# A graph layer's edge loop recast in one-step form with 64-row windows and paced gathers, and a setup that turns raw x

## The edit

Setup: x is turned raw by TensorE as its pieces land; the mean is taken out through the weights (each column less its mean), and 1/std is applied where the products are read from PSUM. The third block is gone: its maxima across partitions are made by TensorE, its index work moves into the product block. Edge loop: windows are 64 nodes, two of them side by side in one PSUM bank (partitions 0-63 and 64-127); the stages of one edge tile (scores, maxima, messages, sums, stores) all run in its own step; the one-hots of a step are made two groups at a time from a row kept in PSUM; the exponentials are written twice, to PSUM for the messages and to the ring for the sums. The chunks of linear-attention context run behind the chain. Lags of the node stages go from 6 to 9 down to 5 to 8. GpSimd's gathers of group 1 wait for the second feed-forward product, of group 2 for the turned scores and of group 3 for the turned maxima, each of an earlier stage.

```diff
+WIN = 64
+NB = GI // 2
-LAG_MERGE, LAG_SUM, LAG_FF1, LAG_FF2 = 6, 7, 8, 9
+LAG_MERGE, LAG_SUM, LAG_FF1, LAG_OUT = 5, 6, 7, 8
...
+                def turn_pair(p):
+                    if p >= 2:
+                        pe.wait_ge(S("xnT_kept"), p - 1)
+                    n = min(2, NT - 2 * p)
+                    pe.wait_ge(S(f"x{(2 * p + n - 1) // XC}_in"), 16)
+                    pe.wait_ge(S(f"x{2 * p // XC}_in"), 16)
+                    for j in range(n):
+                        for t in range(CT):
+                            mm = T.transpose(bank[p % 2][:, (j * CT + t) * P:(j * CT + t + 1) * P],
+                                             big[:, 2 * p + j, t * P:(t + 1) * P], ident[:, :])
...
-        with nc.Block() as block:
-            @block.gpsimd
-            def _(pool):
-                pool.partition_all_reduce(cmax, rmax, P, RMAX).then_inc(S("cmax_made"), 1)
-                pool.wait_ge(S("order_checked"), 1)
...
-                        made, used = number(pool, k + 1), None
+                        made, used, pace = number(pool, k + 1), None, None
                         if not known_below(k, 2):
-                            used = number(pool, GI * (k - 2) + g + 1)
+                            used = number(pool, NB * (k - 2) + g // 2 + 1)
+                        if g == 1 and not known_below(k, LAG_FF1 + 2):
+                            pace = ("ff2_done", number(pool, k - LAG_FF1 - 1))
+                        if g >= 2 and not known_below(k, 1):
+                            pace = (("scores_turned", "max_turned")[g - 2], number(pool, k))
                         pool.wait_ge(S("idx_made"), 2)
                         if g == 0:
                             pool.wait_ge(S("idx_made"), made)
+                        if pace is not None:
+                            pool.wait_ge(S(pace[0]), pace[1])
                         if used is not None:
                             pool.wait_ge(S("sums_done"), used)
                         gather(pool, u, g)
...
-                def edge_hot(k, g):
-                    if not known_below(k, 1):
-                        dve.wait_ge(S("sums_done"), GI * (k - 1) + g + 1)
-                    tiles = slice(g * TG, (g + 1) * TG)
-                    V.tensor_tensor(hot[:, tiles, :], iota_row[:, :].unsqueeze(1).to_broadcast([P, TG, P]),
...
+                    for n in range(NB):
+                        if not known_below(k, 1):
+                            dve.wait_ge(S("sums_done"), NB * (k - 1) + n + 1)
+                        tiles = slice(n * 2 * TG, (n + 1) * 2 * TG)
+                        V.tensor_tensor(hot[:, tiles, :], iota_ps.unsqueeze(1).to_broadcast([P, 2 * TG, WIN]),
...
-                        V.tensor_tensor(feats, feats, rows[:, :, C:C + HEADS].unsqueeze(3)
+                        V.tensor_tensor(feats, feats, ex[:, g * TG:(g + 1) * TG, :].unsqueeze(3)
                                         .to_broadcast([P, TG, HEADS, HD]), ALU.mult).then_inc(S("scaled"), 1)
...
-                steps(dve, [CONTEXT_A(context), WINDOWS(messages), SUM(products), EDGES(scores), MERGE(merge_weights), FF1(normed),
-                            MERGE(merge), EDGES(maxima), CONTEXT_B(context), EDGES(edge_hots), FF2(outputs), EDGES(differences),
-                            (0, NI - 1, hots_ahead), SUM(sums), FOLD(fold),
...
+                steps(dve, [EDGES(target_scores), EDGES(edge_hots), EDGES(scores), OUT(outputs),
+                            SUM(products), EDGES(maxima), EDGES(differences), MERGE(merge_weights), EDGES(messages), AHEAD(hots_ahead),
+                            CONTEXT(context), SUM(sums), MERGE(merge), SUM(normed), FOLD(fold), SEARCH(search)])
...
-                            mm = T.matmul(bank[2 + g % 2][:, 0:SW], hot[:, g * TG + j, :], ring[:, q, 0:SW],
+                        for c in range(2):
+                            q = (2 * n + c) * TG + j
+                            mm = T.matmul(bank[2 + n][c * WIN:(c + 1) * WIN, 0:SW], hot[:, q, :], ring[:, u * TI + q, 0:SW],
...
-                steps(pe, [CONTEXT_A(context), EDGES(scores), WINDOWS(first_sums), MERGE(mixer), WINDOWS(other_sums), EDGES(turn_scores),
-                           CONTEXT_B(context), FF2(ff2), FF1(turn_normed), EDGES(turn_maxima), SUM(project), FF1(ff1), FOLD(fold),
...
+                scores(0, 0)
+                steps(pe, [EDGES(turn_scores), FF1(first_ff1), EDGES(turn_maxima), SUM(project), FF1(other_ff1),
+                           EDGES(first_sums), EDGES(other_sums), AHEAD(scores_ahead), CONTEXT(context), FF1(ff2),
+                           FOLD(fold), MERGE(mixer), SUM(turn_normed), SEARCH(search)])
```

More of the change, by code:

```diff
@@ L117, in gps_layer @@
         ring = sb("ring", [P, 2 * TI, RW])
-        hot = sb("hot", [P, TI, P])
-        hotT = sb("hotT", [P, IE], BF16)
+        hot = sb("hot", [P, TI, WIN])
+        lists = sb("lists", [P, 2, NB * GE], BF16)
         ident = sb("ident", [P, P])
@@ L202, in gps_layer, with chain @@
         T = nc.tensor
-        def chain(eng, name):
-            count = [0]
+        def chain(eng, name, start=0):
+            count = [start]
             def then(ins):
@@ L300, in _ @@
                 settle()
-                then(pool.tensor_scalar(viol, t, float(P), None, ALU.is_ge))
+                then(pool.tensor_scalar(viol, t, float(WIN), None, ALU.is_ge))
                 settle()
@@ L332, in _, with stats @@
                 settle()
[L333 to L348, removed]
+                then(V.tensor_tensor(iota_win[:, :], iota_win[:, :], iota_col[:, :], ALU.add))
+                def stats(n):
                     dve.wait_ge(S(f"x{n}_in"), 16)
@@ new lines, in maximum, with split_targets @@
+                def maximum(i):
+                    dve.wait_ge(S("keys_kept"), i + 1)
+                    if not known_below(i, 1):
+                        dve.wait_ge(S("key_max"), i)
+                    V.tensor_tensor(rmax, rmax, big[:, bass.ds(i, 1), :].rearrange("p a c -> p (a c)"),
+                                    ALU.max).then_inc(S("key_max"), 1)
+                def split_targets(n):
+                    lo, hi = TARGETS[n], TARGETS[n + 1]
+                    dve.wait_ge(S("adst_made"), hi)
+                    for s in range(3):
+                        part = adst_p[:, lo:hi, s * HEADS:(s + 1) * HEADS]
+                        V.tensor_copy(part, adst_s[:, lo:hi, :]).then_inc(S("adst_split"), 1)
+                        if s < 2:
+                            dve.wait_ge(S("adst_split"), 3 * n + s + 1)
+                            then(V.tensor_tensor(adst_s[:, lo:hi, :], adst_s[:, lo:hi, :], part, ALU.subtract))
+                            settle()
@@ new lines, in _ @@
+                sweep(dve, STOPS[1], STOPS[2], 0, 0, evacuate)
+                split_targets(0)
+                dve.wait_ge(S("lists_turned"), 6)
+                V.tensor_scalar(br_f, br_f, LOWEST, None, ALU.mult).then_inc(S("breaks_made"), 1)
+                sweep(dve, STOPS[2], STOPS[3], 0, 0, evacuate)
+                dve.wait_ge(S("lists_made"), 3)
+                then(V.tensor_reduce(bad[0:NI, 0:1], rises, AX_X, ALU.add))
+                then(V.tensor_reduce(bad[0:1, 1:2], g_viol, AX_X, ALU.add))
@@ new lines, in _ @@
+                settle()
+                V.tensor_tensor(bad[:, 2:3], bad[:, 0:1], bad[:, 1:2], ALU.add).then_inc(S("order_checked"), 1)
+                sweep(dve, STOPS[3], STOPS[4], 0, 0, evacuate)
+                dve.wait_ge(S("max_across"), 1)
+                then(V.tensor_scalar(bad[0:1, 0:1], bank[1][0:1, 0:1], 1.0, None, ALU.min))
+                settle()
+                V.tensor_copy(bad_i[:, :], bad[0:1, 0:1]).then_inc(S("bad_made"), 1)
+                dve.wait_ge(S("lists_copied"), 6)
@@ new lines, in _ @@
+                for u in range(2):
+                    V.tensor_copy(idx[:, u, :], srcT[:, u, :]).then_inc(S("idx_made"), 1)
+                dve.wait_ge(S("weights_in"), n_weights)
+                then(V.tensor_scalar(wproj_s[:, :, :], wproj_s[:, :, :], 0.5, None, ALU.mult))
+                then(V.tensor_scalar(hbg2[:, :], hbg2[:, :], 0.5, None, ALU.mult))
+                then(V.tensor_scalar(prow[:, :], prow[:, :], 0.5, None, ALU.add))
+                sweep(dve, STOPS[4], TARGETS[2], 0, 0, evacuate)
@@ new lines, in _ @@
+                split_targets(1)
+                sweep(dve, TARGETS[2], NT, 0, 0, evacuate)
+                split_targets(2)
+                maximum(NT - 1)
+                dve.wait_ge(S("max_across"), 2)
+                then(V.tensor_reduce(mg[:, 1, 2:2 + CT], bank[0][:, 0:C].rearrange("p (t n) -> p t n", t=CT), AX_X, ALU.max))
+                settle()
+                for t in range(CT):
+                    V.tensor_scalar(sc[:, 0, t * P:(t + 1) * P], ones[:, :], mg[:, 1, 2 + t:3 + t], None, ALU.mult
+                                    ).then_inc(S("max_spread"), 1)
@@ L419, in _, with keep_pair @@
+                dve.wait_ge(S("max_across"), 3)
```

(112 more changed lines are left out.)

659 lines of the change are left out of this document (338 added, 321 removed).

## What the kernel has to compute

```python
xn = layernorm(x)
# graph attention, 4 heads of 64
h = xn @ W;  a_src, a_dst = per-head sums of h * att_src, h * att_dst
e = leaky_relu(a_src[src] + a_dst[dst], 0.2)
ex = exp(e - segment_max(e, dst)[dst])
gnn = sigmoid(segment_sum(ex * h[src], dst) / segment_sum(ex, dst) + bias)
# linear attention, 8 heads of 32, with a gate
q, k, v = xn @ Wqkv;  k = softmax(k, over nodes);  ctx = k^T v per head
gate = sigmoid(gelu((xn * ln_g + ln_b) @ Wg1 + bg1) @ Wg2 + bg2)
x = x + gnn + ((q @ ctx) * gate) @ Wproj + bproj
# feed-forward (256 -> 1024 -> 256) on the 3124 nodes of largest routing weight
x2 = layernorm(x);  w = x2 @ wr + br
y = (gelu(x2 @ w1 + b1) @ w2 + b2) * w        # for the selected nodes, else 0
out = x + x2 + y
```

## Baseline

| | before |
|---|---|
| runs | 1858.18, 1878.3, 1884.57 us (median 1878.3) |
| profiled execution's span | 1851.8 us |
| TensorE matmul busy | 1287.7 us (70%) |
| VectorE busy | 1143.7 us (62%) |
| ScalarE busy | 581.1 us (31%) |
| GpSimd busy | 1051.5 us (57%) |
| DMA, mean | 129 GB/s, 238.78 MB |

### One profiled run, no edit

How to read it: one execution, slowest core, us unless ns; L and a number is a source line. 1 busy time by engine, 2 the same in 40 slices (tenths; PEclk the granted TensorE clock), 3 DMA queues, 4 the chain that set the end, 5 groups by cost and what they waited for, 6 DMA issues and landing times. The chain is left out here.

```text
span 1851.8 us, 29244 instructions
## 1 busy us (share of the span) xinstructions
PE 1287.7 (70%) x6983; PEld 1075.4 (58%) x6983; DVE 1143.7 (62%) x2878; ACT 581.1 (31%) x1399; POOL 1051.5 (57%) x872
## 2 busy tenths in 40 slices
PE   1896267645677786777588678776877778777962
PEld 1675146534566675665577566665766657666851
DVE  8786247546566565665566666565765657657647
ACT  2343233201233232332233233332333323334540
POOL 4000627677757677666666667677666767667000
PEclk9998678876788888888798888888888888888985
DMA  9455546454444444444454445444444444444104
GB/s 276 143 191 143 120 119 174 129 135 130 125 128 123 128 135 124 126 119 130 107 135 131 114 128 133 128 130 126 132 117 130 126 128 132 114 133 124 50 1 139
DMA packets 191732, 238.78 MB, mean 129 GB/s; under 512 B 63595, under 2 KB 156331, under 8 KB 191583
## 3 DMA queue, kind: packets, MB, share of 16 engines
q0 software_dynamic: 39936, 110.81, 24.0%
q1 hardware_dynamic: 151751, 127.46, 23.2%
HBM read 179.75 MB, written 58.41 MB: 129 GB/s over the span
## 5 line engine op out<-in xcount | busy, mean ns | idle before, releaser
L615 POOL DMA_INDIRECT ring<-feat_d,idx x832 | 1025.8, 1233 | 488.8 <-issue 260.1
L1488 PE MATMUL bank<-ring,hot 128*128 128x265 f32 x1664 | 425.7, 409 | 56.7 <-issue 47.1
L1488 PEld LDWEIGHTS bank<-ring,hot 128*128 128x128 f32 x1664 | 319.5, 198 | 127.2 <-issue 67.9
L1095 DVE TENSOR_TENSOR_SCAN forth<-brk,bank 16x512 f32<-16x512 f32 x52 | 62.8, 1207 | 380.9 <-remote 352.7
L1517 PEld LDWEIGHTS bank<-late,w_s 128*128 128x128 f32 x1568 | 241.2, 242 | 17.9 <-ACT late L1348 7.5
L1324 ACT ACTIVATE wout<-bank 128x265 f32<-128x265 f32 x208 | 78.2, 387 | 534.3 <-remote 405.1
L1124 DVE TENSOR_TENSOR ring<-ring 128x1024 f32<-128x1024 f32 x208 | 240.4, 1218 | 5.6 <-issue 5.6
L1517 PE MATMUL bank<-late,w_s 128*128 128x128 f32 x1568 | 236.6, 323 | 7.7 <-ACT late L1348 7.7
L1456 PE MATMUL bank<-ident,srow 16*128 16x16 f32 x208 | 32.7, 271 | 287.1 <-issue 170.1
L1456 PEld LDWEIGHTS bank<-ident,srow 16*128 16x128 f32 x208 | 28.7, 207 | 300.3 <-issue 300.3
L1468 PE MATMUL bank<-w_s,hT 128*128 128x256 f32 x784 | 187.6, 392 | 7.2 <-ACT hT L1355 3.6
(11 more groups left out here) (226 smaller groups left out, 1753.7 us busy)
## 6 DMA issues: line engine op xcount, KB each, us to landing
parts_d<-wout SPq DMA_DIRECT2D x208, 132.5 KB
dlb<-dloc_d SPq DMA_DIRECT2D x52, 512.0 KB
ring<-feat_d,idx POOLq DMA_INDIRECT x832
parts_d<-hot SPq DMA_DIRECT2D x50, 265.0 KB, 2.7
parts<-parts_d SPq DMA_DIRECT2D x49, 265.0 KB
xs<-in_x SPq DMA_DIRECT2D x74, 128.0 KB
feat_d<-parts SPq DMA_DIRECT2D x49, 130.0 KB, 2.6
big<-in_x SPq DMA_DIRECT2D x7, 896.0 KB, 11.1
```

Of the source, the lines that this page charges most:

```text
L615: pool.indirect_dma_start(out=ring[:, u * TI + q, 0:AW], out_offset=None, in_=feat_d, in_offset=bass.IndirectOffsetOnAxis(ap=idx[:, u, q:q ...
L1095: V.tensor_tensor_scan(forth[:, :], brk[:, 0:GE], bk_t[0:TI, :], LOWEST, ALU.add, ALU.max).then_inc(S("forth_made"), 1)
L1488: mm = T.matmul(bank[2 + g % 2][:, 0:SW], hot[:, g * TG + j, :], ring[:, q, 0:SW], start=(j == 0), stop=(j == TG - 1))
```

## Expected

The edge loop was taken as bound by GpSimd's gathers, 24.1 us a step plus some wait. 1878 less 160 (loop), 25 (setup) and 12 (tail) gave 1681, put at 1670 us; 8 times in 10 between 1585 and 1780.

## Timing with the edit

Change in run time: -8.5%.

The changed kernel took 1717.7 us, median of 4 runs (1706.15 to 1725.19), against 1878.4 us before (1858.18 to 1884.57): ratio 0.9149, 95% interval 0.9073 to 0.9224. The profiled execution after has a span of 1717.1 us.

What follows compares the result with a forecast made beforehand.

Steps and rivals of the forecast that it cites:

- faster: Whole kernel: faster than before by over 2%, chance 0.92; within 2% 0.05, slower 0.03.
- bind only when VectorE or TensorE lags: GpSimd's three added waits in the edge loop: release points lie within one step of the ideal order; no separate size.
- the strongest way to a slower kernel: Edge loop: GpSimd waits for the step's own chain, next rows land late; 29 us a step, 1880 us; slower 0.03.
- The limit of the loop: Edge loop: 25.5 us a step expected, limited by GpSimd's 24.1 us (16 x 1.50) plus some wait.
- the other 4.5 us a step: Edge loop: GpSimd's waits on rows landed, index copies and window sums of two tiles back; ceiling 234 us over 52 steps.
- the term of the loop: Edge loop: 52 steps, each 3.1 us shorter, 160 us gained.
- a slot of the gathers' ring coming free half a step sooner: Two-slot ring in the edge loop: one-step scores, maxima, messages and sums free a slot about half a step sooner.
- The setup: Ahead of the loop: turning raw x while it loads and dropping the third block save an estimated 25 us.
- the tail: After the loop: loses one step of lag, about 12 us; the output stage stays.
- the two halves of 64 columns might overlap: Window sums on TensorE: if the column halves overlap, the sums (88.2 us, 8.4 a step) fall too.

## Review

### Why the prediction was right, and where its steps failed

The prediction was 1670 us with a range of 1585 to 1780; the measured 1717.7 us lies in it, and "faster" was right. The gain was 161 us where 208 us were forecast. Three of its steps were wrong, and the largest single cause of the gain was not among its reasons: that the time fell into the range is in part luck.

The main cause of the gain in the loop was missed. It is the three waits that the change adds to GpSimd's gathers (for the second feed-forward product, the turned scores and the turned maxima). While GpSimd issues gathers one behind the other, most of TensorE's completion signals do not reach the other engines; they come together 2 to 3 us after the run ends. Of the signals whose matmuls ended beside the fourth or a later gather of such a row, 82 to 98% were over 1 us late, of those with no gather under way 0 to 5%. In the changed order without the waits, 16 gathers ran in one piece in every step, the signals were silent for 18.9 us in each, and the kernel took 2226.8 us, 504.5 us more than with them. The same three waits added to the kernel before, and nothing else, took it from 1889.6 to 1810.4 us, about half of the whole gain; there the signal of the turned target scores came 4.7 us after their matmuls in place of 7.7. The prediction said that the waits "bind only when VectorE or TensorE lags" and took them as the strongest way to a slower kernel. In fact GpSimd pauses two or three times a step after the change, mostly for 2 to 3 us, and it is the absence of the waits that makes the kernel slower. They do not end the late signals: a signal of TensorE came 2.5 us late in the mean after the change and 1.8 us before (500 to 1400 us).

The limit of the loop was wrong. The prediction took 24.1 us a step as what GpSimd alone needs, from 1233 ns a gather and 0.27 us between two, and forecast 25.5 us. But 1233 ns was an average over gathers of several kinds: 54 that met VectorE's one-hots took 3.90 us, 108 that met its messages 1.42 us, the other 670 took 0.99. After the change they take 0.95 to 1.0 us, and GpSimd needs 16 x 1.25 = 20.0 us.

For the messages the second operand's place is the reason: in PSUM 0.95 us, put back into SBUF 1.35 us. Before the change, the lengthened gathers that started during a message ended 0.83 us after that instruction did. The Trainium skill, on the page SBUF — State Buffer, section "SBUF: two separate sides", says that VectorE and GpSimd share one pair of ports as an exclusive lock, and that a VectorE instruction with two SBUF inputs, against a GpSimd operation that reads SBUF, keeps it for the whole instruction; the 0.83 us behind the instruction's end agree.

For the gathers of 4 us the reason is not shown: with the one-hots reading SBUF again they did not come back (1.08 us), and 42 of the 47 had ended 0.12 to 0.13 us after a bf16 comparison that followed the one-hots. The lengthening cost little: with both operations reading SBUF again the gathers rose to 1075 ns in the mean and the kernel took 1731.0 us against 1722.2.

So GpSimd's work does not set the step: 79 us more of it cost 8.7 us, and the waits made the old order faster with gathers as long as before (1263 ns). What is left is the chain of one edge tile (scores turned, scanned, turned back, messages, sums) with TensorE's late signals in it: VectorE waited 353 us for the turned scores before, and 211 us for the turned maxima after. That this chain sets the step is argued from these waits and not shown by itself.

The prediction had put the other 4.5 us a step down to rows landed, index copies and window sums; 41 of GpSimd's own waits, 100 us over the span, were for signals of the window sums that came when no recorded matmul ended, so part of what was put down to the sums was the lateness of their signals.

So the term of the loop was mis-sized: 160 us forecast, 89 us by the two profiles (28.2 to 26.5 us a step, 52 steps), up to 115 us by the medians. The prediction expected that a slot of the gathers' ring coming free half a step sooner would nearly close the gap to what GpSimd alone needs; 6.5 us a step remain above those 20.0 us.

The other terms held, as far as the scatter of single profiles lets one say. The setup was forecast 25 us shorter and measured 30.4 us shorter up to the first window sum (that point moved by 9 us between two profiles with the setup of before), the tail 12 against 15.3 us.

That the two halves of 64 columns might overlap on TensorE was left open. They do: 16 matmuls of 128 columns in a row took 3.83 us before the change, and 32 of 64 columns took 3.80 us in the changed kernel without the waits, both at a granted clock of 1.00.

```profile
1010.76 3.83 PE L1488 MATMUL bank<-ring,hot 128*128 128x265 f32 x16
```

```profile
989.88 3.80 PE L1621 MATMUL bank<-ring,hot 128*64 128x265 f32 x32
```

With the waits the sums fell by less, from 8.2 to 6.1 us a step (425.7 and 317.8 us over 52); why they don't run at that pace there is open.

What was tried and is not the cause: the bytes that the gathers move. With a quarter of the bytes in as many gathers the kernel took 1713.4 us against 1722.2, and VectorE's wait for the turned maxima was 235 us against 231. What counts is how many gathers follow one another undisturbed: with 8 instead of 16 a step, and no waits, the longest stretch without a signal of TensorE fell from 18.9 to 10.2 us and the step from 36.2 to 25.2 us.

What stays open: how the rest of the gain in the loop divides between the order within one step and the windows of 64, which of the three waits does most, and what in a gather holds TensorE's signals (its issue, the fetching of its 128 rows or its landing). An estimate of that rest: the changed kernel took 1722.2 us and the old order with the waits 1810.4, 88 us apart, of which the shorter setup and tail are 46 us by the two profiles; about 40 us are left for order and windows together. The windows and the order were not tried apart.

### What to carry to other kernels

Work out an engine's own need from the durations that no other engine disturbed, not from the mean of a group; the spread of a group tells whether there are two kinds. Where an engine waits for a product of TensorE and the page says "remote", compare the time at which the semaphore was raised with what GpSimd was issuing. On such a chain, try to make the indirect gathers wait for the very results that the chain needs, so that no long row of them runs while those results are due: idle time of an engine that isn't full can be worth more than its work.

### What the runs showed of the hardware

- Signals of TensorE come late when their matmuls end in a row of gathers that GpSimd issues one behind the other. In rows of 16 (20.1 us) there was none, in the median, from 4.4 us after the start to 3.2 us after the end; in rows of 8 (9.8 us) the stretch without one was 10.2 us. Five stages that had been issued over 8 us were signalled within 0.25 us. A quarter of the bytes a row made no difference. Of the signals of VectorE and ScalarE, 2 of 12824 were over 1 us late.
- Between gathers that VectorE lengthens, TensorE's signals pass: in the kernel before and in the same with the three waits, 77 and 80% of those whose matmuls ended in the first three gathers of a row, counted anew behind each gather of over 1.1 us, were at most 1 us late.
- A gather's time on GpSimd depends on what VectorE does beside it. Started during a multiplication of 128x1024 fp32 with both operands in SBUF, 56 of 87 took over 1.1 us and ended 0.83 us (median) after it; with one operand in PSUM none of 172 did, at about 0.95 us each. Gathers of some 4 us stood beside four one-hot comparisons and a bf16 comparison of 128x2048; which of them holds a gather for so long is not shown.
- Matmuls of 64 columns into the two halves of a bank, taken in turn, run two at a time: 32 of 128*64 by 265 took 3.80 us, 16 of 128*128 by 265 took 3.83 us, both at a granted clock of 1.00.
- TensorE's granted clock in the loop was 0.88 in the mean from 800 to 1200 us after the change (0.85 before), and 0.69 without the waits. In a step of the latter it fell from 1.00 to 0.50 after TensorE had stopped (it waited 15.7 us for ScalarE, which itself waited for a late signal of TensorE), and rose again after TensorE had work: the low clock follows the waiting there and makes it dearer.
